# Splitting the operands of the M·Wo folds in an adaLN attention kernel, with Wo's copies ahead of the last modulation pieces

### What does this kernel compute?

```python
mod = (silu(c) @ wmod).reshape(2, 6, 1, 512)      # sa, ca, ga, sb, cb, gb
h = layernorm(x) * (1 + ca) + sa
q = (h @ Wq.T + bq)                               # every 4th of 32 heads is used
sig_q = elu(q) + 1
num = einsum('bshd,hde->bshe', sig_q, M)
den = einsum('bshd,hd->bsh', sig_q, z) + 1e-6
attn = repeat(num / den, 4, axis=2).reshape(b, s, 4096) @ Wo.T
x = x + gate(ga) * attn
h = layernorm(x) * (1 + cb) + sb
x = x + gate(gb) * routed_lora_ffn(h)
return x                                          # 2 x 512 x 512, fp32
```

### What was edited?

Each fold was one fp32 matmul (two instructions) on `mT` and `wosum`. It becomes three fp32r matmuls on split operands. `M` is split by GpSimd in one piece, its high part in the space of the second layer's gates. `Wo`'s high part is rounded by ScalarE into `MW[0]`, and its low part is subtracted by GpSimd in place of `wosum`. SyncE waits for the third copy of `Wo`'s second half before it loads `mod3`, `mod4` and `mod5`. These are computed in later units, and the second gate is finished during the first token tile. The broadcast of the second gate waits for the folds.

```diff
-MOD_STEPS = {2: 2, 8: 3, 10: 4, 13: 5}
+MOD_STEPS = {2: 2, 11: 3, 13: 4, 15: 5}
+MODT_STEPS = {3: 2, 11: 3, 13: 4, 15: 5}
+WO_STEPS = {12: (0, 1), 13: (2, 3, 4), 14: (5, 6, 7)}
...
+        mT_lo = nc.alloc_sbuf_tensor_at("mT_lo", [P, HEADS, D], F32R, offset=m_at)
...
+        mT_hi = nc.alloc_sbuf_tensor_at("mT_hi", [P, HEADS, D], F32R, offset=g_at)
...
                 sp.dma_start(wosum[:, 4 * a:4 * a + 4, :], wo_d[0][:, a]).then_inc(wo_in[0][a], 16)
+            sp.wait_ge(wo_in[2][1], 16)
             for name in ITEMS[5:10]:
                 load(name)
...
                 sp.wait_ge(gate_out[g], 16)
+                if g:
+                    sp.wait_ge(mw_done, HEADS)
...
+            def wo_lo(h):
+
+                pool.wait_ge(woh_ready, h + 1)
+                pool.tensor_tensor(MW[1][:, h, :], wosum[:, h, :], MW[0][:, h, :].bitcast(F32), ALU.subtract).then_inc(wol_ready, 1)
...
-            for n in range(1, HEADS, 2):
-                q_split(n)
+            pool.wait_ge(m_in, 16)
+            pool.tensor_scalar(mT_hi[:, :, :], mT[:, :, :], 1.0, 1.0, ALU.mult, ALU.mult).then_inc(mh_ready, 1)
+            pool.wait_ge(mh_ready, 1)
+            pool.tensor_tensor(mT_lo[:, :, :], mT[:, :, :], mT_hi[:, :, :].bitcast(F32), ALU.subtract).then_inc(ml_ready, 1)
+            q_split(1)
+            wo_lo(0)
+            wo_lo(1)
+            q_split(3)
+            for h in range(2, HEADS):
+                wo_lo(h)
+            q_split(5)
+            q_split(7)
...
+            def wo_hi(h):
+
+                act.wait_ge(wo_in[G - 1][h // 4], 16)
+                act.activation(MW[0][:, h, :], wosum[:, h, :], ACT.Copy).then_inc(woh_ready, 1)
...
-                if u in (6, 15):
-                    gate_row(u // 15)
+                for h in WO_STEPS.get(u, ()):
+                    wo_hi(h)
+                if u == 6:
+                    gate_row(0)
...
                 if s == 0:
                     den_rows(1)
+                    gate_row(1)
...
-                if u in (9, 12):
-                    mod_finish(u // 3 - 1, u // 3)
+                if u in (12, 14):
+                    mod_finish(u // 2 - 4, u // 2 - 3)
...
+            gate_cols(1)
             for s in range(TILES):
                 attn_out(s)
...
             def fold(h):
 
-                if h % 4 == 0:
-                    pe.wait_ge(wo_in[G - 1][h // 4], 16)
+                pe.wait_ge(wol_ready, h + 1)
                 if h == 0:
-                    pe.wait_ge(m_in, 16)
+                    pe.wait_ge(ml_ready, 1)
                     pe.wait_ge(lo_ready, TILES)
...
-                pe.matmul(ps_fold[h][:, :], mT[:, h, :], wosum[:, h, :], start=True,
-                          stop=True).then_inc(mw_done, 1)
+                for i, (m, w) in enumerate(((mT_hi, 0), (mT_hi, 1), (mT_lo, 0))):
+                    ins = pe.matmul(ps_fold[h][:, :], m[:, h, :], MW[w][:, h, :], start=(i == 0), stop=(i == 2))
+                ins.then_inc(mw_done, 1)
...
-                if u in (3, 13):
-                    mod_transpose(2 if u == 3 else 5)
-                if u in (5, 14):
-                    gate_transpose(u // 14)
+                if u in MODT_STEPS:
+                    mod_transpose(MODT_STEPS[u])
+                if u == 5:
+                    gate_transpose(0)
...
-                if u in (8, 11):
-                    mod_transpose(u // 3 + 1)
...
                 project(s, last[:2])
+                if s == 0:
+                    gate_transpose(1)
                 project(s, last[2:])
```

More of the change, by code:

```diff
@@ L84, in build @@
         ring = sb("ring", [P, RING, SLOT])
+        m_at = nc.sbuf_base
         mT = sb("mT", [P, HEADS, D])
+        mT_lo = nc.alloc_sbuf_tensor_at("mT_lo", [P, HEADS, D], F32R, offset=m_at)
         lb_hi = sb("lb_hi", [P, HID], F32R)
@@ L90, in build @@
         rrow = sb("rrow", [P, S], F32R)
+        g_at = nc.sbuf_base + B * HID * 4
         gates = sb("gates", [P, 2, B, HID])
+        mT_hi = nc.alloc_sbuf_tensor_at("mT_hi", [P, HEADS, D], F32R, offset=g_at)
         mrow = sb("mrow", [P, HID])
@@ L195, in build @@
         wo_in = [[sem(f"wo_in{g}_{a}") for a in range(2)] for g in range(G)]
+        mh_ready, ml_ready, woh_ready, wol_ready = sem("mh_ready"), sem("ml_ready"), sem("woh_ready"), sem("wol_ready")
         mw_done, mwh_ready, mwl_ready = sem("mw_done"), sem("mwh_ready"), sem("mwl_ready")
@@ L745, in _ @@
                     apply(2 * u - 1)
-                if u in (4, 14):
-                    gate_cols(u // 14)
+                if u == 4:
+                    gate_cols(0)
                 if u == 8:
```

### What does the profiler show before the change?

How to read it: one execution, slowest core, us unless ns; L and a number is a source line. 1 busy time by engine, 2 the same in 40 slices (tenths; PEclk the granted TensorE clock), 3 DMA queues, 4 the chain that set the end, 5 groups by cost and what they waited for, 6 DMA issues and landing times.

```text
span 173.1 us, 2419 instructions
## 1 busy us (share of the span) xinstructions
PE 163.2 (94%) x842; PEld 125.3 (72%) x842; DVE 103.1 (60%) x256; ACT 78.3 (45%) x165; POOL 77.2 (45%) x99
## 2 busy tenths in 40 slices
PE   6978989899999999999999999999999999999990
PEld 2344548688556876466668898898988989899980
DVE  4824772534574376655615798776764646656683
ACT  3025565419944445656311781552543507257410
POOL 2444879800111156254993269997220312202132
PEclk9999999999999999999999999999999999999996
DMA  4999999999999999322000930000101010100104
GB/s 129 361 366 412 423 410 422 418 308 212 216 232 261 219 260 235 94 97 94 28 4 8 346 142 0 0 0 0 64 19 43 0 61 4 62 0 0 61 4 182
DMA packets 7372, 26.82 MB, mean 155 GB/s; under 512 B 1576, under 2 KB 1848, under 8 KB 5184
## 3 DMA queue, kind: packets, MB, share of 16 engines
q1 hardware_dynamic: 6352, 20.37, 31.0%
q0 software_dynamic: 864, 6.29, 17.6%
q10 hardware_dynamic: 144, 0.00, 0.0%
HBM read 24.52 MB, written 2.14 MB: 154 GB/s over the span
## 4 chain that ended last, share of the span: by engine, by line
PE 78%; DMA 8%; POOL 5%; DVE 4%; issue 1%; SPq 1%; ACT 1%; DVEq 0%; ACTq 0%
PE bank L1008 25%; PE bank L936 19%; PE bank L1026 5%; PE bank L1024 5%; PE bank L1025 5%; PE bank L987 4%; DMA ring<-wq_dram 4%; DMA ring<-wmod_dram 4%; POOL WQ L341 3%; PE bank L886 3%; PE bank L1045 3%; PE bank L950 2%; PE bank L921 2%; POOL WQ L334 1%; PE bank L910 1%
## 5 line engine op out<-in xcount | busy, mean ns | idle before, releaser
L936 PE MATMUL bank<-HT,WQ 128*128 128x512 f32 x192 | 48.9, 402 | 2.3 <-ACT HT L433 1.4
L936 PEld LDWEIGHTS bank<-HT,WQ 128*128 128x128 f32 x192 | 34.7, 188 | 15.2 <-issue 3.9
L433 ACT ACTIVATE bank<-bank,mods 128x128 f32<-128x128 f32 (+1 forms) x38 | 16.3, 478 | 21.3 <-PE bank L921 21.3
L1008 PE MATMUL bank<-MW_hi,ql 128*128 128x512 f32 x64 | 25.0, 391 | 0.0
L670 DVE SCALAR_TENSOR_TENSOR sig<-bank,bqs,et 128x512 f32<-128x512 f32 x16 | 12.0, 750 | 20.3 <-ACT et L477 20.3
L475 ACT ACTIVATE et<-bank,bqs 128x512 f32<-128x512 f32 x16 | 11.0, 684 | 25.9 <-PE bank L936 25.9
L1024 PE MATMUL bank<-WQ,HT 128*128 128x328 f32 x64 | 21.2, 331 | 0.0
L1026 PE MATMUL bank<-WQ,HT 128*128 128x328 f32 x64 | 20.0, 313 | 0.0
L315 POOL TENSOR_SCALAR rs<-mv 128x1 f32<-128x1 f32 (+2 forms) x11 | 2.6, 239 | 32.2 <-DVE mv L619 31.9
L395 POOL TENSOR_TENSOR x_sb<-et,x_sb 128x512 f32<-128x512 f32 x7 | 9.1, 1293 | 15.8 <-DVE et L833 15.7
L364 POOL DMA_DIRECT2D wosum<-wo_dram x6 | 5.8, 1033 | 22.9 <-DMA wosum<-wo_dram 22.9
(11 more groups left out here) (133 smaller groups left out, 316.1 us busy)
## 6 DMA issues: line engine op xcount, KB each, us to landing
ring<-wmod_dram SPq DMA_DIRECT2D x6, 1024.0 KB, 9.8
wosum<-wo_dram POOLq DMA_DIRECT2D x6, 1024.0 KB, 11.4
x_sb<-x_dram SPq DMA_DIRECT2D x8, 256.0 KB, 6.9
wosum<-wo_dram SPq DMA_DIRECT2D x2, 1024.0 KB, 10.7
ring<-rscr SPq DMA_DIRECT2D x2, 1024.0 KB, 5.6
out_dram<-x_sb SPq DMA_DIRECT2D x7, 256.0 KB, 2.0
ring<-fw_dram SPq DMA_DIRECT2D x2, 655.0 KB, 15.8
ring<-wq_dram SPq DMA_DIRECT2D x2, 512.0 KB, 9.3
```

What stands on the lines that cost most here:

```text
L433: return act.activation(dst, src, ACT.Identity, bias=shift, scale=scale)
L936: ins = pe.matmul(ps_main[u % 2][:, :], WQ[:, w, h, k, :], HT[:, b, half, k, :], start=(half == 0 and k == 0 and w == 0), stop=(half == 1 ...
L1008: ins = pe.matmul(ps_main[t % 2][:, :], lhs, MW[w][:, h, :], start=(h == 0 and a == 0 and w == 0), stop=(h == HEADS - 1 and a == 1))
```

### How fast was the old version?

| what | value |
|---|---|
| median of three runs | 176.22 us (174.97 to 176.88) |
| the profiled execution's own time | 174.94 us |
| its span in the trace | 173.1 us |
| TensorE matmul (PE) busy | 163.2 us, 94% |
| VectorE (DVE) busy | 103.1 us, 60% |
| ScalarE (ACT) busy | 78.3 us, 45% |
| GpSimd (POOL) busy | 77.2 us, 45% |
| moved by DMA | 26.82 MB |
| share of PE in the chain that ended last | 78% |

### What was predicted before the run?

The prediction took TensorE to bound the kernel where the change acts. From 176.2 us it took off 1.4 for the folds and added 5 for the wait for `mod3`: 179.8 us, range 174.6 to 184.5.

### Faster or slower?

The kernel now needs 10.8% more time.

The changed kernel took 194.94 us (193.78 to 195.48, 4 runs) against 175.81 (174.97 to 176.88, 4 runs) of the kernel before on the same occasion: a ratio of 1.108, 95% interval 1.099 to 1.116. It is 19 us slower. The span grew from 173.1 to 192.6 us.

The account below looks back on a forecast made before the run.

Parts of the forecast that it names:

- TensorE bounds the kernel here, so its waits reach the end: Query units: TensorE, busy 94% of the span, works nearly without a gap, so gains or waits go straight to the end.
- Folds save 1.4 us: Folds on TensorE: three split matmuls cost 0.69 us against 0.86 per fold; eight folds save about 1.4 us.
- TensorE reaches mod3 at 55.4 us: After query unit 10: TensorE comes to `mod3` at 55.4 us, about 2.2 us sooner than the 57.7 before.
- The third copy lands near 54 us: Transfers of `Wo`: four accumulating loads back to back, 5.1 us each, the first issued at 32 us, land it near 54.
- The strongest way to the other side: Accumulating loads run faster than 5.1 us without other traffic, `mod3` lands before TensorE asks: 174.8 us; no separate chance given.
- mod3 takes 5.3 us at half the engines: Load of `mod3` against two more accumulating loads: at half the engines it takes 5.3 us and lands near 60.
- the wait, put at 5 us: TensorE after query unit 10: it waits about 5 us for `mod3`, the loss term of the sum.
- The later pieces land in time: Modulation pieces loaded after `mod3`: they land in time, with no wait added to the sum.
- The token tiles are as before: Token tiles: an unstated assumption, with no term for them in the sum.
- The splits fit into idle time: ScalarE and GpSimd: their splits fit into their idle time, with no cost added to the sum.

### Why was the prediction wrong?

The main cause of the measured outcome, 194.94 us against 175.81, is the late request of `mod3`, a modulation piece of 1 MB: SyncE waits for the third copy of `Wo`'s second half before it asks for it, TensorE comes to it after query unit 10, waits 12.4 us, and runs on at half clock. About 7 us of the 12.4 are its slow landing beside `Wo`'s accumulating loads, 12.1 us in place of 4.8 with the last two of them held back. With SyncE's one wait taken out the kernel took 180.97 us, 14.0 less. The prediction named this stall and its direction, and said 179.8 us with a range to 184.5. The time lies above the range.

- **TensorE bounds the kernel here, so its waits reach the end: held.** Its 12.4 us of waiting and what followed are the +14.9 us at the first projection, and with the wait for `Wo`'s copy taken out of SyncE's list the time fell by 14.0.
- **Folds save 1.4 us: held for the folds, but another microsecond was lost beside them.** Four folds took 2.85 us where four unsplit ones take 3.4 (eight instructions at 0.43). With both stalls repaired (no wait for `Wo`'s copy, and the second gate's transfers behind the denominators'), the second projection matmul started at 83.32 us; with the folds unsplit on top and the splits gone, at 84.61, 1.3 us later; in the kernel before at 83.76. So the folds gave 1.3 us, and what was moved beside them took 0.9 back. Where that went is in the trace. Before, the matmuls of `mod3` (1 us) stood ahead of query unit 8, and the matmuls behind that unit began at 47.68 us. Moved away, they left a wait of 0.56 us for VectorE's result and a slower unit of 3.42 us, and the same matmuls began at 47.64. They had been filling a wait, so moving them freed nothing there, and cost their 1 us later.
- **TensorE reaches mod3 at 55.4 us: off by 0.8 us.** It was 56.2 (68.55 - 12.37), because of the point above.
- **The third copy lands near 54 us: 2.4 us too early.** It was 56.4. The accumulating loads, alone on the DMA engines, landed at 41.1, 45.6, 51.8 and 56.4 us, 5.1 us apart, as the queue's share had said. But the first needed 9.1 us from its issue at 32, with the second in flight beside it, where the sum had 5.1. The strongest way to the other side, that they run faster without other traffic, is refuted by this.
- **mod3 takes 5.3 us at half the engines: the step that failed.** It took 12.1 us, so the wait, put at 5 us, was 12.4. With the later pieces held back it still took 11.7 us, and with the last two accumulating loads held back 4.8. The 5.3 went wrong twice. It doubled 2.7 us, the bytes at full rate, where a load with the engines to itself took 4.8 from request to landing. And half was too much: beside the accumulating loads, with the later pieces held back, none of mod3's packets moved in the first 2.9 us, and then it had 38% of the engines' time. A packet of an accumulating load took 0.57 us of one engine (63.8% of 7 us on 16 engines, over 125 packets), one of a plain load alone 0.31 (97.2% of 2 us, over 100), for 7 to 8 KB each. The Trainium skill, "DMA: Bandwidth & Descriptors", section "Queues, rings and completion order", says that each DMA engine takes turns between its queues packet by packet. The trace agrees roughly and for a part of the time: in those 7 us, 140 packets of mod3 and 125 accumulating ones passed, nearly equal turns of unequal length, but 67 and 30 in the first two of them. Why nothing of mod3 moved in the first 2.9 us stays open.
- **What a wait of TensorE costs behind it: left out.** At a granted clock of 0.50 the stretch from the matmuls of mod3 to the next transpose took 6.6 us (68.55 to 75.17), and 4.3 us (55.89 to 60.18) in a run that came to it without a wait. That is 2.3 us more, and with the 12.4 it makes 14.7 us, about the 14.9 of the units.
- **The later pieces land in time: held.** Neither mod4 nor mod5 was waited for.
- **The token tiles are as before: a step that the prediction took without saying so, and it failed by 4.6 us.** The second gate, finished later, puts its store and broadcast ahead of the denominators' transfers in SyncE's list. With the gate's transfers moved behind them, alone, the kernel took 192.35 us, 2.6 less; on top of the first repair 178.54 in place of 180.97, 2.4 less.
- **The splits fit into idle time: not settled by the times.** With both stalls repaired, the kernel without splits and with unsplit folds took 177.98 us, with them 178.54, and their intervals overlap. By the traces the splits cost about what the folds gave: with them GpSimd is late with the second layer's weights, a small VectorE instruction on the denominators takes 1.02 us in place of 0.15, and of 1.3 us gained in the units 0.3 is left when the reciprocals are stored. No run changed that alone.

Of the 19.1 us, 16.4 are shown by runs. The other 3 stay partly open. The traces tell where they lie: the units end 0.4 us ahead of the kernel before, and the token tiles lose 3.4 us, 2.6 of them in waits of TensorE. No run isolated the cause of these waits; the candidate that the traces offer is the last section's.

### What carries over to other kernels?

Before a load is put behind a wait, look at what its engines do in the stretch it leaves and in the one it enters: here it left DMA engines idle for 4 us and met accumulating loads whose packets take almost twice as long as its own, so it took 12.1 us where 4.8 would do. An estimate of a transfer from its bytes alone lacks the time before the first packet and behind the last. Moving small matmuls out of a unit is only a gain if they stood on the path; if they filled a wait, they come back as cost elsewhere. And anything made later must be followed through every in-order list that it passes, the queue engine's too: a gate finished one phase later held the transfers of something else.

### What did the runs show of the hardware that was not expected?

A VectorE instruction that starts just behind a GpSimd one can wait it out. Of the four `sig<-sig,ring` multiplies in a row in the token tiles, three take 0.69 us and one 1.78, in the changed kernel, in the one with the gate's transfers moved back and in the one with both repairs. The view of that line in the changed kernel, 116 to 120 us:

```profile
L733 DVE TENSOR_TENSOR sig<-sig,ring x4: 685/689/1780, 116.3 to 118.1; 128x512 f32<-128x512 f32 x4
```

The line of GpSimd beside it, and the same view of the kernel before (99 to 102.6 us):

```profile
117.80 1.55 POOL L368 TENSOR_TENSOR ql<-sig,WQ 128x512 fp32r<-128x512 f32 x1 [3.59 <-ACT WQ L509]
```

```profile
L700 DVE TENSOR_TENSOR sig<-sig,ring x4: 684/685/695, 99.3 to 101.1; 128x512 f32<-128x512 f32 x4
```

The last multiply starts at 118.1, 0.3 us behind GpSimd's subtraction, and ends at 119.9, half a microsecond behind that one's end (119.35). Before, it started at 101.1 and GpSimd's subtraction only at 101.53, and it kept its 0.69 us. In the kernel with unsplit folds the subtraction starts at 102.26 and the last multiply at 102.3, and it takes 1.78 again. So which of the two starts first costs 1.1 us here, and the next four multiplies show it again: their slowest takes 1.76 us in the changed kernel, 0.91 before. That may be a part of what is left of the loss, but no run put it to the test. The Trainium skill, "SBUF — State Buffer", section "SBUF: two separate sides", says that a VectorE instruction with two SBUF inputs and a GpSimd one that reads SBUF need the same pair of ports, and that the one that starts first holds it for its whole instruction. The traces agree: the multiply reads both its inputs from SBUF, as the subtraction does, and it ended 0.5 us behind the subtraction, nearly its own 0.69.
